# Layer 1's edge stage in another order of work on VectorE and TensorE

**Profiler page.** One profiled execution on the slowest core, in us unless ns is written; L12 is line 12 of the kernel. 1 busy time (PEld: TensorE's weight loads), 2 busy tenths in 40 slices (PEclk: granted clock), 3 DMA queues, 4 the chain that ended last, 5 costly groups with the idle time before them and its releaser, 6 DMA issues. The chain is left out here.

```text
span 3983.1 us, 58431 instructions
## 1 busy us (share of the span) xinstructions
PE 2858.5 (72%) x15606; PEld 2409.6 (60%) x15606; DVE 2787.1 (70%) x7263; ACT 1075.7 (27%) x2327; POOL 2602.0 (65%) x2567
## 2 busy tenths in 40 slices
PE   5666665065555699999999677777777777777774
PEld 2245444033333699999999666666666666666663
DVE  8966665177776899999999466666666666665664
ACT  0033333011111566666666201111111111111111
POOL 0077777677772677777777356666666666666664
PEclk9955656555555799999999887788877788777776
DMA  1044444255553788888888432233333232322320
GB/s 43 17 111 112 109 108 100 46 111 110 111 111 93 220 254 254 259 254 255 258 256 250 122 93 85 82 90 89 89 88 86 84 89 87 87 85 87 87 84 24
DMA packets 536033, 495.52 MB, mean 124 GB/s; under 512 B 159535, under 2 KB 416975, under 8 KB 535746
## 3 DMA queue, kind: packets, MB, share of 16 engines
q1 hardware_dynamic: 292706, 216.76, 19.2%
q0 software_dynamic: 87936, 173.22, 17.8%
q10 hardware_dynamic: 155232, 103.58, 8.4%
HBM read 290.84 MB, written 212.46 MB: 126 GB/s over the span
## 5 line engine op out<-in xcount | busy, mean ns | idle before, releaser
L1415 PE MATMUL e_psK<-WE,e_kTm 128*128 128x128 f32 x6272 | 844.5, 304 | 0.0
L1415 PEld LDWEIGHTS e_psK<-WE,e_kTm 128*128 128x128 f32 x6272 | 839.2, 221 | 0.5
L1008 POOL DMA_INDIRECT n_t<-scratch_T,n_idx x392 | 572.0, 1459 | 225.6 <-issue 161.2
L1197 POOL DMA_INDIRECT out<-e_mean,sidx x392 | 389.7, 994 | 347.2 <-DVE e_mean L1324 256.6
L422 POOL DMA_INDIRECT scratch_E<-n_drows,n_idx x392 | 383.4, 978 | 297.2 <-DVE n_drows L412 184.2
L1217 DVE SCALAR_TENSOR_TENSOR e_kTm<-e_et,e_psT 128x512 f32<-128x512 int32 x784 | 476.8, 677 | 136.2 <-PE e_psT L1405 136.2
L1074 PE MATMUL n_psQ<-WN_hi,n_hi 128*128 128x384 f32 x1568 | 538.3, 343 | 28.7 <-DVE n_lo L997 26.7
L1074 PE MATMUL n_psQ<-WN_lo,n_hi 128*128 128x384 f32 x1568 | 528.4, 337 | 0.0
L1074 PE MATMUL n_psQ<-WN_hi,n_lo 128*128 128x384 f32 x1568 | 528.3, 337 | 0.0
L1188 POOL DMA_INDIRECT e_kv<-scratch_KV,scol x392 | 375.2, 957 | 163.8 <-issue 119.1
L589 POOL DMA_INDIRECT e_srow<-scratch_HA,scol x392 | 375.1, 957 | 125.2 <-issue 123.4
(11 more groups left out here) (226 smaller groups left out, 4987.4 us busy)
## 6 DMA issues: line engine op xcount, KB each, us to landing
n_x<-in_x SPq DMA_DIRECT2D x196, 256.0 KB
scratch_KV<-n_qkv ACTq DMA_DIRECT2D x98, 512.0 KB
scratch_HA<-n_rows ACTq DMA_DIRECT2D x98, 264.0 KB
scratch_T<-e_out SPq DMA_DIRECT2D x98, 264.0 KB
n_ha<-scratch_HA SPq DMA_DIRECT2D x98, 264.0 KB
n_nt<-in_nt_flat SPq DMA_DIRECT2D x98, 256.0 KB, 3.5
out<-n_x SPq DMA_DIRECT2D x98, 256.0 KB
scratch_QX<-n_x SPq DMA_DIRECT2D x98, 256.0 KB
```

Of the source, the lines that this page charges most:

```text
L1008: pool.indirect_dma_start(t0[b.slot(4)][:, g, :], None, d["T0"][:, :], bass.IndirectOffsetOnAxis(ap=idx[b.slot(4)][:, g:g + 1], axis=0)).t ...
L1197: pool.indirect_dma_start(d["out"][:, :], bass.IndirectOffsetOnAxis(ap=keep["sidx"][:, t0 + g:t0 + g + 1], axis=0), mean[n % MEANS][:, g, ...
L1415: mm = pe.matmul(psK[n % 2][:, g, :], kTm[n % 2][:, t, g * P:(g + 1) * P], keep["WE"][:, t, :], start=(t == 0), stop=(t == ETYPES - 1))
```

**Old kernel.**

| | before |
|---|---|
| median of 3 runs (lowest to highest) | 3976.54 us (3972.48 to 3979.45) |
| profiled execution, its time | 3984.84 us |
| its span in the trace | 3983.1 us |
| TensorE matmul busy over the span | 2858.5 us (72%) |
| VectorE busy | 2787.1 us (70%) |
| GpSimd busy | 2602.0 us (65%) |
| ScalarE busy | 1075.7 us (27%) |
| mean granted TensorE clock (1 is full speed) | 0.769 |

**Computes.**

```python
q_dst = Q[dst]                                   # gathered: 50,000 x 128
k_src = K[src]
k_t = _type_matmul(k_src, W_edge, edge_type)     # one of 8 matrices of 128 x 128 per edge
scores = jnp.sum(q_dst * k_t, axis=-1) / scale
scores = scores * mu[edge_type]
attn = _sparse_softmax(scores, dst, N)           # softmax over the edges of one destination
weighted_v = V[src] * attn[:, None]
out = jax.ops.segment_sum(weighted_v, dst, num_segments=N)
...
x = x + out
```

**Modification.** On VectorE a step now begins with the older blocks (`add_up`, `finish`), then takes softmax parts, `by_type(s)` and last `scores(s - 1)`. On TensorE `turn_back` comes ahead of `turn_messages`, and the small transposes stand at the end of the step or behind `turn_k`. A group's softmax takes five steps (`at_step(s, 0..4)`) in place of three. The lag becomes 7, with one more buffer of `kv` and of `qx`. psR gets two banks, so that a group needn't wait for the tails of the one before; psK gives up one of its two for that, and `through_edges(n)` waits for the product of block n - 1. `decay` gets two buffers.

```diff
-    LAG = 6
-    KVS, QXS, MEANS = 9, 11, 3
+    LAG = 7
+    KVS, QXS, MEANS = 10, 12, 3
...
-        psK = [ctx.enter_context(nc.psum_tensor(f"e1_psK{i}", [P, G, P], F32)) for i in range(2)]
-        psV, psM, psB, psR = (ctx.enter_context(nc.psum_tensor(f"e1_{n}", [P, 512], F32)) for n in ("psV", "psM", "psB", "psR"))
+        psR = [ctx.enter_context(nc.psum_tensor(f"e1_psR{i}", [P, 512], F32)) for i in range(2)]
+        psK = ctx.enter_context(nc.psum_tensor("e1_psK", [P, G, P], F32))
+        psV, psM, psB = (ctx.enter_context(nc.psum_tensor(f"e1_{n}", [P, 512], F32)) for n in ("psV", "psM", "psB"))
...
-        def stage(s):
-
-            for k, end in enumerate(ends_at):
-                if 0 <= s - end - 2 <= 2:
-                    return k, s - end - 2
-            return None, None
+        def at_step(s, i):
+
+            return next((k for k, end in enumerate(ends_at) if s == end + 2 + i), None)
...
                 for s in STEPS:
-                    k, i = stage(s)
-                    if i == 1:
-                        shifted(k)
-                    elif i == 2:
-                        den_over_tiles(k)
-                    if s < NB:
-                        by_type(s)
-                    if 0 <= s - 1 < NB:
-                        scores(s - 1)
-                    if i == 0:
-                        maxima(k)
-                    elif i == 1:
-                        part_sums(k)
-                    elif i == 2:
-                        sums_of_weights(k)
                     if 0 <= s - LAG - 1 < NB:
                         add_up(s - LAG - 1)
                     if 0 <= s - LAG - 2 < NB:
                         finish(s - LAG - 2)
-                    if i == 0:
+                    if (k := at_step(s, 1)) is not None:
                         max_over_tiles(k)
+                    if (k := at_step(s, 2)) is not None:
+                        part_sums(k)
+                    if (k := at_step(s, 3)) is not None:
+                        den_over_tiles(k)
+                    if s < NB:
+                        by_type(s)
+                    if (k := at_step(s, 0)) is not None:
+                        maxima(k)
+                    if 0 <= s - 1 < NB:
+                        scores(s - 1)
+                    if (k := at_step(s, 1)) is not None:
+                        shifted(k)
+                    if (k := at_step(s, 3)) is not None:
+                        sums_of_weights(k)
...
-                    if k:
-                        pe.wait_ge(tail_done, k)
-                    pe.transpose(psR[0:L, 0:P], score[k % 2][:, :], ident[:, :]).then_inc(rows_t, 1)
+                    if k >= 2:
+                        pe.wait_ge(tail_done, k - 1)
+                    pe.transpose(psR[k % 2][0:L, 0:P], score[k % 2][:, :], ident[:, :]).then_inc(rows_t, 1)
...
-                    if n >= 2:
-                        pe.wait_ge(prod_done, n - 1)
+                    if n:
+                        pe.wait_ge(prod_done, n)
...
                 for s in STEPS:
-                    k, i = stage(s)
-                    if i == 0:
-                        turn_rows(k)
-                    elif i == 1:
-                        turn_max(k)
                     if s < NB:
                         turn_k(s)
-                    if i == 2:
-                        turn_den_in(k)
+                    if (k := at_step(s, 0)) is not None:
+                        turn_rows(k)
+                    if (k := at_step(s, 4)) is not None:
+                        turn_inverse(k)
                     if 0 <= s - 1 < NB:
                         through_edges(s - 1)
+                    if 0 <= s - LAG - 1 < NB:
+                        turn_back(s - LAG - 1)
                     if 0 <= s - LAG < NB:
                         turn_messages(s - LAG)
-                    if 0 <= s - LAG - 1 < NB:
-                        turn_back(s - LAG - 1)
-                    if i == 0:
+                    if (k := at_step(s, 0)) is not None:
                         turn_ends(k)
-                    elif i == 1:
+                    if (k := at_step(s, 1)) is not None:
+                        turn_max(k)
+                    if (k := at_step(s, 2)) is not None:
                         turn_weights(k)
-                    elif i == 2:
-                        turn_inverse(k)
+                    if (k := at_step(s, 3)) is not None:
+                        turn_den_in(k)
...
                 for s in STEPS:
-                    k, i = stage(s)
                     if 0 <= s - LAG < NB:
                         weigh(s - LAG)
-                    if i == 1:
-                        exponential(k)
+                    if (k := at_step(s, 4)) is not None:
+                        tails(k)
                     if 0 <= s - LAG < NB:
                         chained(s - LAG)
-                    if i == 1:
+                    if (k := at_step(s, 1)) is not None:
+                        exponential(k)
+                    if (k := at_step(s, 2)) is not None:
                         weights(k)
-                    elif i == 2:
-                        tails(k)
```

More of the change, by code:

```diff
@@ L1111, in edges_1 @@
         away, ones = sb("away", [1, len(SIZES), L]), sb("ones", [L, P])
-        same, decay, cont = sb("same", [L, P]), sb("decay", [L, P]), sb("cont", [L, 1])
+        same, decay, cont = sb("same", [L, P]), some(2, "decay", [L, P]), sb("cont", [L, 1])
         far, far_n = sb("far", [L, P]), sb("far_n", [L, P])
@@ L1222, in scores @@
                     dve.wait_ge(k_done, n + 1)
-                    dve.tensor_tensor(prod[n % 2][:, :, :], qx[n % QXS][:, :, 0:P], psK[n % 2][:, :, :], ALU.mult).then_inc(prod_done, 1)
+                    dve.tensor_tensor(prod[n % 2][:, :, :], qx[n % QXS][:, :, 0:P], psK[:, :, :], ALU.mult).then_inc(prod_done, 1)
                     dve.wait_ge(prod_done, n + 1)
@@ L1232, in maxima @@
                     dve.tensor_tensor(same[:, :], dr[:, 1:P + 1], dr[:, 0:P], ALU.is_equal).then_inc(mask_done, 1)
-                    dve.tensor_tensor(decay[:, :], dr[:, 1:P + 1], dr[:, 2:P + 2], ALU.is_equal).then_inc(mask_done, 1)
+                    dve.tensor_tensor(decay[k % 2][:, :], dr[:, 1:P + 1], dr[:, 2:P + 2], ALU.is_equal).then_inc(mask_done, 1)
                     dve.tensor_tensor(cont[:, :], dr[:, 1:2], dr[:, P:P + 1], ALU.is_equal).then_inc(mask_done, 1)
@@ L1236, in maxima @@
                     dve.tensor_scalar(far[:, :], same[:, :], 1.0, BIG, ALU.subtract, ALU.mult).then_inc(far_done, 1)
-                    dve.tensor_scalar(far_n[:, :], decay[:, :], 1.0, BIG, ALU.subtract, ALU.mult).then_inc(far_done, 1)
+                    dve.tensor_scalar(far_n[:, :], decay[k % 2][:, :], 1.0, BIG, ALU.subtract, ALU.mult).then_inc(far_done, 1)
                     dve.wait_ge(rows_t, k + 1)
-                    dve.tensor_copy(row[:, :], psR[0:L, 0:P]).then_inc(row_done, 1)
-                    dve.tensor_scalar(top[:, :], psR[0:L, 0:P], -1.0e9, None, ALU.max).then_inc(row_done, 1)
+                    dve.tensor_copy(row[:, :], psR[k % 2][0:L, 0:P]).then_inc(row_done, 1)
+                    dve.tensor_scalar(top[:, :], psR[k % 2][0:L, 0:P], -1.0e9, None, ALU.max).then_inc(row_done, 1)
                     dve.wait_ge(row_done, 2 * k + 2)
@@ L1249, in max_over_tiles @@
                         low = tiles_of(k - 1)[2]
-                        dve.tensor_copy(psR[0:1, AT_M + TS:AT_M + L], max_row[(k - 1) % 2][:, low:low + 1]).then_inc(slot_set, 1)
+                        dve.tensor_copy(psR[k % 2][0:1, AT_M + TS:AT_M + L], max_row[(k - 1) % 2][:, low:low + 1]).then_inc(slot_set, 1)
                     else:
-                        dve.memset(psR[0:1, AT_M + TS:AT_M + L], -BIG).then_inc(slot_set, 1)
+                        dve.memset(psR[k % 2][0:1, AT_M + TS:AT_M + L], -BIG).then_inc(slot_set, 1)
                     dve.wait_ge(slot_set, k + 1)
-                    dve.tensor_tensor_scan(max_row[k % 2][:, 0:L][:, ::-1], away[:, k, ::-1], psR[0:1, AT_M:AT_M + L][:, ::-1], -BIG,
+                    dve.tensor_tensor_scan(max_row[k % 2][:, 0:L][:, ::-1], away[:, k, ::-1], psR[k % 2][0:1, AT_M:AT_M + L][:, ::-1], -BIG,
                                            op0=ALU.add, op1=ALU.max).then_inc(max_row_done, 1)
@@ L1258, in shifted @@
                     dve.wait_ge(max_t, k + 1)
-                    dve.tensor_copy(max_in[:, :], psR[0:L, AT_C:AT_C + 1]).then_inc(max_in_done, 1)
+                    dve.tensor_copy(max_in[:, :], psR[k % 2][0:L, AT_C:AT_C + 1]).then_inc(max_in_done, 1)
                     dve.wait_ge(max_in_done, k + 1)
@@ L1271, in part_sums @@
                     dve.wait_ge(exp_done, k + 1)
-                    dve.tensor_copy(decay[:, P - 1:P], ex[:, P:P + 1]).then_inc(decay_done, 1)
+                    dve.tensor_copy(decay[k % 2][:, P - 1:P], ex[:, P:P + 1]).then_inc(decay_done, 1)
```

(42 more changed lines are left out.)

**Effect.** The edit saved 5.1% of the run time.

The kernel after takes 3773.15 us (median of 4 runs, 3771.65 to 3775.41) against 3976.86 us before (4 runs): a ratio of 0.9489, 95% interval 0.9477 to 0.9501. The prediction was 3785 us, range 3740 to 3845.

A forecast was written before the change was run, and what follows sets the result against it. Before, waits between TensorE and VectorE bound the stage at 17.24 us a step; after, GpSimd at about 15.1 us. Losing 2.1 us over some 90 steps gives 190 us, less a few at the drain: 3785 us, range 3740 to 3845.

The forecast's parts named there:

- The ring of waits: TensorE and VectorE in the changed stage: said to set the 17.24 us step before, with TensorE waiting 4.4 us a step.
- GpSimd takes over: GpSimd's twelve indirect DMAs, issued back to back once the scan wait goes, were to set a step of about 15.1 us.
- 190 us from the steady steps: Some 90 steady steps of the changed stage, each forecast to lose 2.1 us.
- a few lost at the ends: Pipeline ends: filling already paced by gathers, no gain there; one more step of lag costs a few us at the drain.
- the 2.2 us in front of a block's first write: GpSimd's wait for finished rows, 126.9 us in 1000 us before; the forecast step of about 15.1 us leaves it out.
- The ring by itself: TensorE and VectorE waiting on each other after the change: about 13 to 14 us a step, not seen in full.
- TensorE idle some 2 us: TensorE after the change was to stand idle about 2 us a step, waiting for gathered K.
- TensorE's 12.6 us a step: TensorE's busy time per step in the profile before, 728 of 1000 us.
- The slower side: Single psK bank and softmax parts put VectorE's step behind the matrices: step grows about 1.28 us, 4090 us; slower 0.05.

**Why the prediction was right.**

The main cause of the 204 us: VectorE's scan of an older block no longer stands between a block's matrices and TensorE's next transposes, where TensorE had waited 4.4 us a step for it. With that one move made alone (scan and finish first in VectorE's step, nothing else changed) the old kernel took 3782.01 us, beside 3982.09 us for the kernel before, measured with it; with all of the change it took 3773.15 us, against 3976.86 us before.

- **The ring of waits was the limit before: right.** TensorE waited 256.7 of 1000 us for the scan before, and 0.0 after. The old kernel without GpSimd's 392 indirect DMAs that write the finished rows still took 3955.05 us, so GpSimd didn't set its pace.
- **GpSimd takes over and caps the gain at about 15.1 us a step: right.** Its twelve indirect DMAs follow each other with 0.30 us between them, 15.28 us a step. The new kernel without the 392 writes took 3409.29 us and ran at about 11.2 us a step.

  The Trainium skill ("Perfetto Trace Analysis", section "What 'DMA-bound' means") counts an issuing engine whose track is solid DMA slices as one way of being DMA-bound, and these slices as the writing of descriptors rather than the moving of data. The trace agrees: a gather's slice is 0.96 us and its data land 2.8 us after issue, while the DMA engines are a third busy; the track isn't quite solid, for the slices fill 76% and the gaps of 0.30 us the rest.
- **190 us from the steady steps, a few lost at the ends: the sum right, its parts off, and the closeness in part luck.** Of the 212.7 us that GpSimd no longer waits, about 171 come from the steady steps (1.9 us each, not 2.1). The sum took all of the 2.2 us in front of a block's first write for a wait that goes; 0.3 us of it is the issue gap, which stays, so GpSimd's step is 15.28 and not 15.1 us. At the ends some 42 us came that the prediction had given nothing or less: the wait of 26.6 us in front of the first write is gone (with the scan and finish moved alone it was 5.9 us), and the waits while the pipeline drains fell from 33.3 to 17.8 us. The two misses, about 19 us too much and about 42 us too little, partly cancel, and so the total came out as near as 12 us.
- **The ring by itself at 13 to 14 us, TensorE idle some 2 us: too slow.** With the 392 writes left out the ring of the new kernel ran at about 11.2 us, VectorE busy 94% of it. With them, TensorE is idle 4.0 us a step waiting for K. The prediction carried TensorE's 12.6 us a step over from before. That figure held a slower clock. The transposes that turn the totals back stood shortly behind the pause before and stand right behind the matrices now; they took 435 ns before and 273 ns after, the granted clock went from 0.80 to 0.84 and 0.83 (from 2500 and from 3000 us), and the busy time fell to about 11.3 us a step. This error cost nothing, since GpSimd hid it.
- **The slower side (VectorE's step wholly behind the matrices, on the one psK bank): didn't come.** VectorE's spreading of K runs under the matrices in the trace after (one block's from 3003.88 to 3008.75 us, beside matrices from 3003.98 to 3013.59 us), and TensorE has no wait for psK.

The five-step softmax, the second bank, the lag and the buffers bring some 9 us here, which isn't clear of nothing, since the intervals of the two kernels overlap. They are not worthless: without the 392 writes, the old kernel with scan and finish first took 3617.35 us and the kernel with all of the change 3409.29 us, in one run each. Those 208 us wait for GpSimd to become faster. Which of these parts would bring them was not tried one by one.

Putting work back shows the slack. With only the scan behind scores again, the new kernel took 3782.14 us: 3.0 us of waiting a step came back and filled the time in which TensorE waits for K. With the finish there as well it took 3944.59 us, because the freeing of psB (the bank of the transposes that turn the totals back) then came last, the pause grew to 4.1 us, and TensorE's own work grew from 11.6 to about 12.5 us a step. So moving scan and finish is enough for the gain in the old kernel, but the scan needn't leave its old place in the new one: what counts is that the pause and TensorE's work together stay within GpSimd's 15.28 us. Behind scores and scan alone they do, behind scores, scan and finish they don't, and neither did they behind scores, a softmax part and the scan in the old kernel.

**What to carry to other kernels.**

Before you size a gain from a wait that will go, add up the next engine's busy time and its issue gaps per step, also the gap that stays where the wait now lies: the step falls no further than to that sum (here 15.1 us by the prediction's sum, which left out that gap of 0.3 us, and 15.28 us measured). Look at the filling and the draining of the pipeline by themselves; here they brought some 42 us. Where two engines work in turns through one buffer, put the release that belongs to older work first in the releaser's step, and look for all that must come before the buffer is free (here the scan, and in the new order also the finish). Parts of a change that measure nothing may be hidden behind the new limit: take that limit away once, with work left out, to see what they are worth.

**What the hardware showed that was not expected.**

TensorE's busy time per block changed with the way it was made to wait. With scan and finish behind scores in the new kernel it paused 4.1 us a step; the transposes right behind took 399 to 411 ns, the granted clock was 0.78, and its work took about 12.5 us a step. With the scan alone there it paused 3.0 us in the same place; the same transposes took 316 to 320 ns, the clock was 0.82 and the work 11.6 us. Between these two runs, 1.1 us more of waiting came with about 0.9 us more of work a step.

The length of the pause isn't all. The new kernel as it stands pauses 4.0 us a step as well, but ahead of the transposes of K. Those took 397 ns, the transposes behind the matrices 273 ns, the clock was 0.83 to 0.84 and the work only 11.3 us a step. Why the place of the pause matters was not tested. With 1.3 us of waiting a step (92.9 us over 71 scans, the new kernel without the writes) the clock was 0.95.
